# Cross-attention block on one core: reciprocal one step later, spread of the reciprocals behind the next stack fill, context and side tiles all behind the third unit of a step

## The chip, the cores and the metric

The kernel runs on 1 core of a Trainium2 chip. The metric is device time in microseconds of one execution. Engines are called TensorE (PE in the rows), VectorE (DVE), ScalarE (ACT), GpSimd (POOL) and SyncE (SP); SyncE only issues DMAs here.

## What is computed

A transformer cross-attention block over 16 batches, 256 channels, 512 positions, 16 heads of 16 channels, all in float32:

```
q  = layer_norm(x^T + pos);  kv = layer_norm(ctx^T + pos)
Q, K, V = q @ Wq, kv @ Wk, kv @ Wv                  # 16 heads of 16
attn = softmax(Q K^T / sqrt(16)) V                   # per head
r = attn @ Wo + q
out = (gelu(layer_norm(r) @ W1 + b1) @ W2 + b2 + r)^T
```

## The kernel before

Every engine has an instruction list of its own, written out by hand, and waits on semaphores. The first part of the program (to about 1185 us) runs the attention of the 16 batches, the second part the feed-forward layer.

A batch has 16 **steps** s = 0 to 15. Step s treats head group g = s // 4 (4 of 16 heads) and key chunk c = s % 4 (128 of 512 keys). A step has 4 **units** j, one per head of the group. In each unit TensorE makes a score tile for the exponential (`scores`, keys x queries, bank `a_bank`, line 1073) and a score tile for the row maxima (`max_scores`, bank `d_bank`, line 1063), which runs 8 steps ahead (`lead`), so that in steps 8 to 15 it is the next batch's. ScalarE takes the first with an exponential into `probs` (line 675), VectorE reduces the second to its negated maximum (`row_max`, line 803). There are 4 banks of the first kind and 3 of the second, used in turn. Once per step, behind unit `context_after(s)`, TensorE multiplies the values with the probabilities of the step before (`prob_value`, `pv_ps`, line 1084), which must all have been exponentiated.

Other **tiles** stand between units, by two tables from (step, unit) to a list. `A_AT`: transposes of tokens in and out, the projections of keys and queries and the values, all of later batches, taken by ScalarE. `D_AT`: `max`, the transposed maxima of a group, and `wo`, the output projection of the batch before (line 1050, two tiles of six matmuls; VectorE adds the residual, line 835). An entry None leaves a slot in the ring of three banks empty.

Keys and queries are split on GpSimd (`kq_split`, lines 522 and 525) and copied by six DMAs of 128 KB into the **stack** of a head group (`fill_stack`, line 345). `max_scores` of the group's first step waits for it: the stack of group 0 of batch b + 1 is needed at step 8 of batch b.

The attended values of a group go, by ScalarE's `take_pv`, to SBUF and by SyncE's `store_pv` (256 KB, line 351) to memory. When the last group is stored, SyncE loads the sums (`load_ctx`, line 357) and the values (line 362); VectorE takes the reciprocal of the sums (`invert_sums`, line 827) at `INVERT`; SyncE stores it (line 367), waits for that, and loads it spread over the channels (two DMAs of 256 KB, line 371; both in `spread_inverse`). GpSimd's `ctx_split` multiplies (line 532) and splits (538, 541); then `wo` can go. GpSimd's own order in a batch is: copies of the values, `kq_split`, layer norm of tokens, `ctx_split`, `ln_split`, `add_pos`.

`split_max` on VectorE (lines 811 and 813) splits the 128 x 16 maxima of a group into two parts when a group's last maximum is taken, at (3, 3), (7, 3), (11, 3) and (15, 3), for the transposes at (4, 2), (8, 2), (12, 2) and (0, 2).

SyncE issues in the order of its `batch` function and holds everything behind a wait. All its DMAs share one queue.

## Time and profile before

| | us |
|---|---|
| median of 3 runs | 1422.72 |
| lowest and highest | 1415.28, 1424.87 |
| the profiled execution | 1421.83 |
| its span, first to last instruction | 1420.0 |

The profile is of one execution. A view by engine gives the busy time of each; a timeline gives an engine's instructions in order, with what the engine waited for ahead of one in brackets; the chain of waits follows the work that ended last back in time. Names are those of the program without buffer numbers; L803 is line 803. In the trace batch 7 is the one whose first store of attended values is issued at 582.75 us.

### The profile page before, as it was taken

Reading aid. Unit: us, or ns where it says so; the run is one execution under the profiler, and the core shown is the slowest. Engines: PE = TensorE matmul, PEld = TensorE weight load, DVE = VectorE, ACT = ScalarE, POOL = GpSimd, SP = SyncE. Lnnn points to the kernel's source line nnn. Section 1 sums busy time; section 2 is a strip of 40 time slices with the busy share of each in tenths; the row PEclk is TensorE's granted clock in tenths of the full one; section 3 lists DMA queues with packets and bytes.
Section 4 is the critical chain, followed back from the end, with each engine's and each line's share of the span. In section 5 each row is a group of like instructions: output and inputs, shape, how many; then the busy total and the mean of one; then the engine's idle time right before and its main releaser. Section 6 shows DMA issues by size and latency. Waiting matters only on the chain.

```text
span 1420.0 us, 26360 instructions
## 1 busy us (share of the span) xinstructions
PE 1230.4 (87%) x6656; PEld 652.1 (46%) x6656; DVE 950.8 (67%) x1870; ACT 853.7 (60%) x1574; POOL 582.0 (41%) x708
## 2 busy tenths in 40 slices
PE   5798898989898989897989898989897877799998
PEld 4443343444343434343434344434343324588887
DVE  6577776677666677677676776677666744366664
ACT  4166665666565666565566666666565647367664
POOL 4544536263626262626263636262613011221221
PEclk8689998989898989897899898989898978899999
DMA  4825565556555555556455565556555513122121
GB/s 134 149 31 111 110 130 117 107 117 115 120 106 119 107 121 106 120 106 131 80 117 108 117 116 119 107 118 111 106 90 108 107 67 86 65 89 77 71 89 60
DMA packets 75409, 147.77 MB, mean 104 GB/s; under 512 B 15984, under 2 KB 19568, under 8 KB 73328
## 3 DMA queue, kind: packets, MB, share of 16 engines
q1 hardware_dynamic: 70080, 145.27, 48.5%
q10 hardware_dynamic: 5296, 2.11, 0.6%
q8 instruction: 15, 0.25, 0.1%
q14 instruction: 18, 0.15, 0.0%
HBM read 53.49 MB, written 42.47 MB: 68 GB/s over the span
## 4 chain that ended last, share of the span: by engine, by line
PE 50%; DMA 20%; SPq 14%; DVE 5%; issue 5%; ACT 4%; ACTq 2%; POOL 0%; DVEq 0%; POOLq 0%
PE pv_ps L1084 13%; SPq L345 12%; DMA ctx_scratch<-pv_sb 10%; PE d_bank L1063 6%; PE a_bank L1020 6%; PE a_bank L1073 5%; DMA stacks<-parts 4%; PE a_bank L1141 4%; PE d_bank L1050 4%; DMA sums<-ctx_scratch 3%; ACT probs L675 2%; PE pv_ps L1162 2%; PE a_bank L1009 2%; PE d_bank L1162 2%; PE a_bank L1146 2%
## 5 line engine op out<-in xcount | busy, mean ns | idle before, releaser
L803 DVE TENSOR_REDUCE neg_max<-d_bank 128x1 f32<-128x512 f32 x1024 | 647.2, 682 | 190.0 <-PE d_bank L1063 188.5
L675 ACT ACTIVATE probs<-a_bank 128x512 f32<-128x512 f32 x1024 | 551.7, 601 | 227.4 <-PE a_bank L1073 189.5
L1063 PE MATMUL d_bank<-stacks 48*128 48x512 f32 x1024 | 387.7, 487 | 101.3 <-DVE neg_max L803 62.9
L1073 PE MATMUL a_bank<-stacks 50*128 50x512 f32 x1024 | 374.1, 459 | 1.5 <-ACT probs L675 1.2
L1084 PE MATMUL pv_ps<-probs,v_ones 128*32 128x512 f32 x2048 | 307.3, 675 | 41.4 <-ACT probs L675 39.2
L1073 PEld LDWEIGHTS a_bank<-stacks 50*128 50x128 f32 x1024 | 174.8, 200 | 162.5 <-issue 75.5
L1063 PEld LDWEIGHTS d_bank<-stacks 48*128 48x128 f32 x1024 | 177.4, 202 | 141.9 <-DVE neg_max L803 80.4
L560 POOL COPY v_ones<-v_next 128x256 f32<-128x256 f32 x64 | 25.4, 400 | 282.3 <-ACT probs L675 170.6
L1084 PEld LDWEIGHTS pv_ps<-probs,v_ones 128*32 128x32 f32 x2048 | 42.1, 112 | 145.3 <-ACT probs L675 93.4
L735 ACT ACTIVATE stacks<-a_bank,b_col 128x512 fp32r<-128x512 f32 x64 | 44.2, 691 | 69.6 <-PE a_bank L1146 69.2
L1141 PE MATMUL a_bank<-stacks,w_parts 128*128 128x512 f32 x256 | 72.2, 404 | 2.1 <-ACT stacks L723 2.1
L629 POOL COPY r_keep<-r_buf 128x1024 f32<-128x1024 f32 x16 | 20.4, 1272 | 108.5 <-DVE x_in L946 108.5
L1030 PEld LDWEIGHTS a_bank<-w_split_v,ln_parts_k 128*128 128x128 f32 x384 | 50.6, 193 | 30.4 <-issue 13.8
L1050 PE MATMUL d_bank<-ctx_parts,w_split_o 128*128 128x512 f32 x192 | 56.4, 431 | 9.0 <-POOL ctx_parts L541 9.0
L1030 PE MATMUL a_bank<-w_split_v,ln_parts_k 128*128 128x256 f32 x384 | 63.0, 302 | 0.0
L532 POOL TENSOR_TENSOR ctx_raw<-ctx_raw,inv_sum 128x512 f32<-128x512 f32 x32 | 40.2, 1277 | 52.3 <-DMA inv_sum<-inv_scratch 52.3
L827 DVE RECIPROCAL sums<-sums 128x64 f32<-128x64 f32 x16 | 8.8, 553 | 72.0 <-DMA sums<-ctx_scratch 72.0
L1020 PE MATMUL a_bank<-ln_parts_k,w_split_k 128*128 128x512 f32 x192 | 54.3, 420 | 0.2 <-issue 0.2
L1141 PEld LDWEIGHTS a_bank<-stacks,w_parts 128*128 128x128 f32 x256 | 47.4, 191 | 12.6 <-ACT stacks L723 1.3
L1020 PE MATMUL a_bank<-ln_parts_q,w_split_q 128*128 128x512 f32 x192 | 52.6, 410 | 0.0
L823 DVE CAST m_both<-d_bank 32x128 fp32r<-32x128 f32 x64 | 17.7, 276 | 51.9 <-PE d_bank L1040 51.9
L652 ACT ACTIVATE ln_q<-a_bank,vecs 128x512 f32<-128x512 f32 x32 | 24.9, 778 | 45.7 <-PE a_bank L1009 45.6
(112 smaller groups left out, 1695.7 us busy)
## 6 DMA issues: line engine op xcount, KB each, us to landing
stacks<-parts SPq DMA_DIRECT2D x384, 128.0 KB, 4.7
ctx_scratch<-pv_sb SPq DMA_DIRECT2D x64, 256.0 KB
kv_in<-in_ctx_dram SPq DMA_DIRECT2D x16, 512.0 KB, 5.2
x_in<-in_x_dram SPq DMA_DIRECT2D x16, 512.0 KB, 8.9
q_scratch<-ln_q SPq DMA_DIRECT2D x16, 512.0 KB, 6.8
ctx_raw<-ctx_scratch SPq DMA_DIRECT2D x32, 256.0 KB
inv_sum<-inv_scratch SPq DMA_DIRECT2D x32, 256.0 KB
q_res<-q_scratch SPq DMA_DIRECT2D x16, 512.0 KB, 7.4
```

The costliest lines, as they stand in the source:

```text
L345: sp.dma_start(stacks[to:to + D, g, :, :, :].bitcast(F32), parts[rows, kp:qp + 3:qp + 2 - kp, :, :].bitcast(F32)).then_inc(stacked[g], DMA)
L675: act.activation(probs[:, s % 2, j, :], a_tile("sc", b, s, j)[:, :], ACT.Exp, scale=SCALE).then_inc(a_taken, 1)
L735: act.activation(act_hi[i][:, f, :], up_ps[f][:, :], ACT.Gelu, bias=b1_col[:, f:f + 1]).then_inc(gelu_done, 1)
L803: dve.tensor_reduce(neg_max[:, g % 2, column(j ^ 1, c):column(j ^ 1, c) + 1], d_tile("mx", b, q, j)[:, :], AX_X, ALU.max, negate=True).the ...
L1020: m = pe.matmul(ps[:, :], w_split[n][:, w_part, k, cols], ln_parts[n][:, part, k, :], start=(i + k == 0), stop=(i == 2 and k == CT - 1))
L1030: m = pe.matmul(ps[:, 0:C], ln_parts["k"][:, part, k, c * P:(c + 1) * P], w_split["v"][:, w_part, k, :], start=(i + k == 0), stop=(i == 2 ...
L1050: m = pe.matmul(ps[:, :], w_split["o"][:, w_part, k, cols], ctx_parts[:, part, k, :], start=(i + k == 0), stop=(i == 2 and k == CT - 1))
L1063: pe.matmul(ps[:, :], q_rows[:, c * P:(c + 1) * P], k_rows, start=True, stop=True).then_inc(d_made, 1)
L1073: pe.matmul(ps[:, :], k_rows[:, c * P:(c + 1) * P], q_rows, start=True, stop=True).then_inc(a_made, 1)
L1084: m = pe.matmul(pv_ps[32 * j:32 * j + 32, :], v_ones[:, c, head(g, j), :], probs[:, s % 2, j, :], start=(c == 0), stop=(c == KC - 1))
L1141: pe.matmul(up_ps[f][:, :], w1_split[part][:, k, cols], h_hi[:, k, :], start=(k + part == 0), stop=False)
L1162: pe.matmul(down_ps[t][:, :], w2_split[part][:, f, cols], act_hi[i][:, f, :], start=(f + part == 0), stop=False)
```

## The change

Four edits. `INVERT`, VectorE's place for the reciprocal, goes from (3, 1) to (4, 3). On SyncE `spread_inverse` goes from ahead of the store of group 0 to behind the fill of the next batch's group 0, with the load of the residual behind it and both loads of the next tokens together behind that, ahead of the fill of group 1. On TensorE (and ScalarE for its tiles) the context and all side tiles come behind the third unit (j = 2) of a step; where there were two places in a step the tiles now stand together, and the two `wo` go from (9, 3) and (11, 3) to (10, 2) and (11, 2). And VectorE's copy of the maxima becomes a maximum of them with themselves.

```diff
-    A_AT = {(1, 3): [("v", 1, 0)],
-            (2, 2): [("t_in", 2, "k", 0)], (3, 1): [("t_in", 2, "k", 1)],
-            (3, 3): [("t_in", 2, "q", 0)], (4, 2): [("t_in", 2, "q", 1)],
...
+    A_AT = {(1, 2): [("v", 1, 0)],
+            (2, 2): [("t_in", 2, "k", 0)], (3, 2): [("t_in", 2, "k", 1), ("t_in", 2, "q", 0)],
+            (4, 2): [("t_in", 2, "q", 1)],
...
-            (9, 3): [("wo", -1, 0), None], (11, 3): [("wo", -1, 1), None]}
+            (10, 2): [("wo", -1, 0), None], (11, 2): [("wo", -1, 1), None]}
 
     def context_after(s):
-        return 2 if s % 2 == 0 else 1
+        return 2
...
                     if not first:
                         store_pv(b - 1, NG - 1)
                         load_ctx(b - 1)
-                        spread_inverse(b - 1)
                     store_pv(b, 0)
                     if not last:
                         fill_stack(b + 1, 0)
+                    if not first:
+                        spread_inverse(b - 1)
+                    if not first:
+                        load_q(b - 1)
                     if load_more:
                         load(b + 3, "k")
-                    if not first:
-                        load_q(b - 1)
+                        load(b + 3, "q")
                     if not last:
                         fill_stack(b + 1, 1)
                     store_pv(b, 1)
-                    if load_more:
-                        load(b + 3, "q")
...
-                    dve.tensor_copy(max_parts[:, g % 2, 0, :], neg_max[:, g % 2, :]).then_inc(mx_hi, 1)
+                    dve.tensor_tensor(max_parts[:, g % 2, 0, :], neg_max[:, g % 2, :], neg_max[:, g % 2, :],
+                                      ALU.max).then_inc(mx_hi, 1)
...
-                INVERT = (3, 1)
+                INVERT = (4, 3)
```

SyncE in the loop over batches, from the load of the values (L362) to the store of the reciprocals (L367), as a piece of the difference: L351 is the store of group 0, the L345 rows are the six copies of the next batch's stack.

```order
 L362 DMA ctx_raw<-ctx_scratch 128x1x512
+L268 ISA
+L351 ISA
+L351 DMA ctx_scratch<-pv_sb 2x64x512
+L268 ISA x2
+L345 DMA stacks<-parts 16x2x1024 x2
+L345 DMA stacks<-parts 16x2048
+L345 DMA stacks<-parts 16x2x1024 x2
+L345 DMA stacks<-parts 16x2048
 L367 ISA
 L367 DMA inv_scratch<-sums 128x64
```

The store of the reciprocals, its wait and the two loads behind it now come behind the store of group 0 and all six stack copies.

VectorE in the loop at step 3, before: the reciprocal stands behind unit 1's maximum and the first token statistics.

```order
L789 BN_STATS stat_k<-tok_k 128x6 x2
L826 ISA
L827 RECIPROCAL sums<-sums 128x64
L802 REGISTER_ALU
L803 TENSOR_REDUCE neg_max<-d_bank 128x1
```

And at step 4, with the change (lines behind 811 have moved down by one):

```order
L789 BN_STATS stat_q<-tok_q 128x6 x2
L802 REGISTER_ALU
L803 TENSOR_REDUCE neg_max<-d_bank 128x1
L827 ISA
L828 RECIPROCAL sums<-sums 128x64
L802 REGISTER_ALU
L803 TENSOR_REDUCE neg_max<-d_bank 128x1
```

The reciprocal has moved behind six more maxima, the split of the group's maxima and the take of the transposed ones.

TensorE in the loop around the first output projection, before, at step 9: the context (L1084), the last outward transpose, units 2 and 3 and then the projection (L1050).

```order
L1084 MATMUL pv_ps<-probs,v_ones 32x512 x4
L984 REGISTER_ALU
L1009 MATMUL a_bank<-ident,tok_q 128x128 x4
L1073 MATMUL a_bank<-stacks 128x512
L1063 MATMUL d_bank<-stacks 128x512
L984 REGISTER_ALU
L1073 MATMUL a_bank<-stacks 128x512
L989 REGISTER_ALU
L1063 MATMUL d_bank<-stacks 128x512
L1045 ISA
L989 ISA
L1050 MATMUL d_bank<-ctx_parts,w_split_o 128x512 x6
```

And with the change, at step 10: unit 2, the context, and the projection right behind it.

```order
L1074 MATMUL a_bank<-stacks 128x512
L990 REGISTER_ALU
L1064 MATMUL d_bank<-stacks 128x512
L1079 REGISTER_ALU
L1085 MATMUL pv_ps<-probs,v_ones 32x512 x4
L1046 ISA
L990 ISA
L1051 MATMUL d_bank<-ctx_parts,w_split_o 128x512 x6
```

The projection has moved three units and one context later, and context and projection now stand without a unit in between.

## Rows read from the trace of the kernel before

**Rows 1.** The page, first part: busy us, share of the span, instructions.

```profile
PE 1230.4 (87%) x6656; PEld 652.1 (46%) x6656; DVE 950.8 (67%) x1870; ACT 853.7 (60%) x1574; POOL 582.0 (41%) x708
```

**Rows 2.** The span cut by batches: length, busy time by engine, clock, DMA share, GB/s.

```profile
564.20:634.30 70.10, 61.80 (x360) 28.81 (x352) 49.73 (x97) 44.20 (x84) 34.13 (x42) 0.90 0.58 114
634.30:711.40 77.10, 65.51 (x359) 31.04 (x352) 54.70 (x96) 44.26 (x84) 34.02 (x42) 0.85 0.52 104
```

**Rows 3.** TensorE's timeline in batch 7: start, us, instruction, idle before and its releaser.

```profile
577.11 1.39 PE L1063 MATMUL d_bank<-stacks 48*128 48x512 f32 x2 [3.53 <-DVE neg_max L803]
...
578.42 1.94 PE L1084 MATMUL pv_ps<-probs,v_ones 128*32 128x512 f32 x8
...
596.07 1.01 PE L1063 MATMUL d_bank<-stacks 48*128 48x512 f32 x2 [1.95 <-DMA stacks<-parts]
```

**Rows 4.** VectorE's timeline in batch 7.

```profile
575.96 0.55 DVE L827 RECIPROCAL sums<-sums 128x64 f32<-128x64 f32 x1 [4.15 <-DMA sums<-ctx_scratch]
```

**Rows 5.** A stretch behind the first stall, columns as in rows 2.

```profile
577.10:581.80 4.70, 4.69 (x18) 2.09 (x20) 3.76 (x13) 0.96 (x2) 1.67 (x4) 0.50 0.32 103
```

**Rows 6.** TensorE's timeline in batch 7, later: first projection, context of step 12.

```profile
604.71 1.65 PE L1050 MATMUL d_bank<-ctx_parts,w_split_o 128*128 128x512 f32 x6
...
614.75 1.06 PE L1084 MATMUL pv_ps<-probs,v_ones 128*32 128x512 f32 x8
```

**Rows 7.** Chain of waits in batch 7 and in the last batch: start, us, what.

```profile
564.24 9.13 DMA ctx_scratch<-pv_sb
...
573.60 2.33 DMA sums<-ctx_scratch
...
1204.32 4.47 DMA inv_sum<-inv_scratch
```

**Rows 8.** Batch 0: SyncE's store and stack copies, and TensorE's wait.

```profile
95.36 0.69 SPq L351 DMA_DIRECT2D ctx_scratch<-pv_sb  x1
96.29 7.93 SPq L345 DMA_DIRECT2D stacks<-parts  x6
...
108.11 0.50 PE L1063 MATMUL d_bank<-stacks 48*128 48x512 f32 x2 [1.14 <-DMA stacks<-parts]
```

**Rows 9.** SyncE's timeline in batch 7.

```profile
580.86 1.48 SPq L371 DMA_DIRECT2D inv_sum<-inv_scratch  x2
582.75 0.64 SPq L351 DMA_DIRECT2D ctx_scratch<-pv_sb  x1
583.80 8.03 SPq L345 DMA_DIRECT2D stacks<-parts  x6
```

**Rows 10.** A stretch in which only a store of attended values runs, columns as in rows 2.

```profile
566.00:573.00 7.00, 6.66 (x49) 3.16 (x48) 4.92 (x9) 5.68 (x13) 4.47 (x6) 1.00 0.12 40
```

**Rows 11.** GpSimd's timeline: batch 7's last pass on the context, batch 14's first.

```profile
594.74 2.48 POOL L541 TENSOR_TENSOR ctx_parts<-ctx_raw,ctx_parts 128x512 fp32r<-128x512 f32 x2
...
1084.37 2.52 POOL L532 TENSOR_TENSOR ctx_raw<-ctx_raw,inv_sum 128x512 f32<-128x512 f32 x2 [10.69 <-DMA inv_sum<-inv_scratch]
```

**Rows 12.** Landing of the reciprocals' store, all of them; SyncE's spreading loads in batch 14.

```profile
DMA to landing us min/median/max: 3.5/3.8/5.8
...
1078.13 1.27 SPq L371 DMA_DIRECT2D inv_sum<-inv_scratch  x2
```

**Rows 13.** TensorE's timeline in batch 1: stack's arrival and context of step 10.

```profile
176.12 0.71 PE L1063 MATMUL d_bank<-stacks 48*128 48x512 f32 x2 [1.51 <-DMA stacks<-parts]
...
185.84 1.06 PE L1084 MATMUL pv_ps<-probs,v_ones 128*32 128x512 f32 x8
```

**Rows 14.** All instructions of lines 811 and 813: ns min/median/max, first and last start.

```profile
L811 DVE CAST max_parts<-neg_max x64: 164/175/7472, 56.5 to 1156.7; 128x16 fp32r<-128x16 f32 x64
L813 DVE TENSOR_TENSOR max_parts<-neg_max,max_parts x64: 174/176/2297, 57.4 to 1157.6; 128x16 fp32r<-128x16 f32 x64
```

**Rows 15.** Who waited for whom: us in total, times, longest.

```profile
PE pv_ps L1084 <- ACT probs L675: 39.2, 96, 1.4
```

10 rows, old and new, of the table A_AT are left out of this document.

## Prediction

> **What bounds the kernel now.** I read the page first: TensorE is busy 87% of the span, VectorE 67% [rows 1]. So TensorE is nearest to full, and what is to be had is its idle time and its time at half clock. Then the span cut at the stores of the attended values, one batch per stretch: the 13 steady batches from 144.5 to 1062.1 us take 70.6 us on average and 77.1 at most [rows 2]. Then TensorE's own timeline of one batch, the seventh, whose length (70.1 us) is near the mean. It has two stalls. The first, 3.53 us, ends when VectorE takes a score tile again [rows 3]: VectorE had stood 4.15 us at the reciprocal, waiting for the sums to arrive [rows 4], and TensorE fills its three banks and stops. It comes in every batch (3.2 to 3.8 us in batches 1 to 13, 5.5 in batch 14). The second, 1.95 us, waits for the stack of the next batch's first head group [rows 3]; it comes in nearly every batch with 1.2 to 2.2 us. After each the clock is at 0.50 of full (1.2 GHz) for a stretch, after the first until 581.8 us [rows 5]. In it the context's four matmul pairs take 1.94 us, against 1.06 at full clock [rows 3, 6].
>
> I measure from S, the issue of the store of head group 0 (582.75 us in batch 7), and write (step, unit).
>
> **The reciprocal, from (3, 1) to (4, 3).** The chain to it starts at the store of the last head group, 564.24 us: 9.13 us for that store, 2.33 us for the load of the sums, so they are there 11.7 us after its issue [rows 7]. S comes 18.5 us after it; without the 3.53 us stall and the 2.0 us below it would come some 13 us after it. VectorE gets to (4, 3) about half a microsecond past S. The sums are then 1.5 to 2 us early, so this wait goes: -3.5 us a batch (of a small remainder the three banks hide the most). The low clock behind it goes with it: 4.7 us at half rate are 2.35 us of work; some of that stretch is VectorE catching up, so I take -2.0 us, with 1.5 and 2.3 as its ends. The reciprocal's own 0.55 us stays hidden, VectorE being idle a third of the time.
>
> **The stack of the next batch's group 0.** The change takes the two loads of 256 KB that spread the reciprocals from ahead of the store at S, and leaves the store itself ahead of the six stack copies. Do these loads make the stack late? Batch 0 answers: it has none, its store goes out at 95.36, yet the copies take 7.93 us to issue, and TensorE waits until 108.11 us, 12.75 us after the store [rows 8]; in batch 7 it is 13.32 [rows 3, 9]. Other stack fills issue in 5 us. So the store does it: once the fill ahead of it is through, the DMA share is 0.12 for 7 us, two engines of 16 [rows 10]. The whole 256 KB goes through two engines, and the copies behind it have to use these two as well. I expect the stack at S + 12.8. That is half a microsecond less than before, but TensorE is also there 1 us sooner (two context waits of about 0.45 us fewer), so a stall of about 2 us stays, and often its low clock.
>
> The Trainium skill (DMA: Bandwidth & Descriptors, "Why a DMA increments its semaphore by 16 and not by 1", on how many engines) says that a copy is split over the largest number up to 16 that divides the slowest dimension of both its sides. The store's slowest dimension on one side is 2. By that rule too the new order cures nothing here, since the store stays ahead of the copies; the trace agrees, by the share of 0.12.
>
> **The spread reciprocals, behind those copies.** This is the price. Before, the two spreading loads go out 1.9 us before S; GpSimd takes up the context without a wait and is through at S + 14.5; TensorE's first output projection starts at S + 22.0: 7.5 us to spare [rows 6, 9, 11]. After: SyncE is through with the copies at S + 9.1, issues the reciprocals' store at S + 9.4, and it lands behind the stack, at S + 13.5 (3.8 us is its median, 3.5 and 5.8 its ends) [rows 12]. The two loads go out then and need 6.2 us: in batch 14 GpSimd had waited for nothing else, and started 6.24 us after the first was issued [rows 11, 12]. S + 19.7. GpSimd's three passes take 6.1 us: S + 25.8. The projection now stands at (10, 2), behind that unit's context. In batch 1, where the clock stays full, that context ends 10.8 us after the stack's arrival at 176.12, with one projection of 1.65 us in between that now comes later [rows 6, 13]: 9.1 us, so S + 22. TensorE gets there 4 us early at full clock, 1 to 2 us early if the clock was low behind the stack's stall. **This is a new wait in the place of the old one.** From there to the context of step 12 it is 7.6 us (projection 1.65, VectorE's residual and one tile before the fourth next score tile has a bank 1.6, context 1.06, and projection and bank once more): S + 33.4, against S + 32.0 before (614.75) [rows 6]. +1.4 us. With the reciprocals' store and loads at their shortest (3.5, and 5.1 = the second load's 4.47 [rows 7] and 0.6 for the first's issue) the wait ends 1.5 us sooner, at their longest (5.8 and 6.3) 2 us later: 0 to +3.4. I take the middle, since nothing is ahead of the loads. If the wait is long the clock falls again, which costs what it did at the old stall, up to 2.3 us; if short, nothing. +1.1 us.
>
> The loads of the next tokens and of the residual and the fill of group 1 come behind all this: the fill is issued from about S + 18 and lands by S + 30, with step 12 needing it at S + 32; still hidden, with 2 us left. GpSimd's later passes and additions end at S + 38 instead of S + 32, just when the first copy of the values is due, where it used to wait 6 us. No cost, but that cover is used up.
>
> **Context and tiles all behind the third unit.** TensorE waits for ScalarE at the context 39.2 us in all, 96 times, 0.4 us each [rows 15], nearly all at the odd steps, where two units stand between the last exponential and its use. A third unit (0.33 to 0.48 us) covers most. Of seven such waits per batch two stand between S and the stack, where less of them only lengthens the stall, and two more are in the stretch costed above; three remain, 1.3 us, of which I take -1.0. On the other side, context and two tiles in one go (2.2 to 2.9 us) leave VectorE without a new score tile, and its three full banks last 1.9 us. It catches up in the four units behind, which are 1.3 us of TensorE and 2.4 of VectorE, of which only the fourth must wait for a bank. No cost.
>
> **The copy of the maxima as a maximum of two equal operands.** Either takes 0.17 us alone. But the copy once took 7.47 us (in the batch of 77.1 us), the two-operand subtraction never over 2.30 [rows 2, 14]: both are held while GpSimd works, the copy as long as GpSimd makes no pause. So the rare long one goes, -5 us in this profiled execution. At (3, 3) there is a cost: the old stall had put this pair past GpSimd's splitting of keys and queries; now it falls into its last microseconds. Two waits of up to 1.2 us each, half hidden: +0.5 us a batch (0 to 1).
>
> The Trainium skill (SBUF — State Buffer, "Who interferes with whom") says that a VectorE instruction with two SBUF inputs contends with a GpSimd instruction that reads SBUF, just as a copy in a two-port mode does. By it the change removes no contention, and the long one could come again, which would make the sum 5 us less; the subtraction's 2.30 us agrees that it is held at all.
>
> **The sum.** Per batch -3.5 - 2.0 + 1.4 + 1.1 - 1.0 + 0.5 = -3.5 us, times 13 = -46. Batch 14 loses its 5.5 us stall and gains a longer context wait, having fewer tiles before (10, 2): 0. Batch 15: its store and that of the reciprocals now collide, its reciprocal wait shrinks: 0. The long copy: -5. In all -51 on 1421.83 us, the execution's own time beside its span of 1420.0, which is the median (1422.72) but for 0.1%: 1371.
>
> **Rivals.** (A) The context is in time: the loads land sooner, or the low clock behind the stack delays TensorE enough. Then +1.4 + 1.1 becomes 0 to -3.7: 1290 to 1338 us. For it: 7.5 us of slack before; against it: some 12 us of delay. (B) The delay is longer and the kernel slower: the reciprocals' store lands only behind everything on the two clogged engines, and the loads share theirs with three transfers of 512 KB. The other terms sum to -4.9 us; so the point is 4.9 us of delay, GpSimd's passes ending at S + 29.3, 3.5 us later than I have it. At S + 31.5 it is 2.2 us a batch, and 1422 + 29 - 5 = 1446 us. For it: 5.8 us seen for that store behind loads. Against: the engines are drained at S + 13. (C) A swap: the reciprocal still waits at (4, 3), because the rest is faster and brings VectorE there sooner, or the full 2.3 us of new low clock and the longest delay come together: 1395 to 1425.
>
> **Chances.** Forecast, 1339 to 1394: 0.50. (A) 0.24. (C) 0.17. (B) 0.09. This kernel's measurement can tell about 1%, 14 us, from no change: faster 0.78, same 0.13, slower 0.09. The range leaves out the better half of (A) and most of (B): 1316 to 1410.
>
> **What would show it.** The reciprocal waits under 0.5 us. The stack stall stays at 1.5 to 2.5 us and ends 12.8 us after S. GpSimd waits some 10 us for the spread reciprocals, and TensorE 1 to 4 us for the split context at (10, 2). The batches take 66 to 67 us. I am wrong if the stack stall vanishes (then the loads, not the store, had made it), if there is no wait at (10, 2) (A), or if the batches stay at 70 us.

## Result and the profile after

The changed kernel takes 1444.76 us (median of 4 runs, 1440.15 to 1450.92); the kernel before took 1423.8 us beside it (4 runs, 1415.28 to 1438.37). The ratio is 1.019, with a 95% interval of 1.015 to 1.024. The prediction said 1371 us and faster; it is wrong in sign. Ratios here and below leave out runs more than 1.5% above the fastest of the same kernel, so they can differ by 1% from the quotient of the medians.

The page of the profiled run (1440.15 us, span 1438.4), which answers to [rows 1], shows a TensorE that is busier, not idler, at about the same clock (0.919 against 0.900):

```profile
PE 1308.0 (91%) x6656; PEld 708.4 (49%) x6656; DVE 965.8 (67%) x1870; ACT 849.4 (59%) x1574; POOL 582.5 (40%) x708
```

It is no more work, the 6656 matmuls are the same: a score matmul and a maxima matmul start together where both have a bank, and one after the other where the second has to wait, and then their time counts apart. Of the 1024 maxima tiles 852 start within 0.03 us of a score matmul before, 554 after. Next, who waited for whom, for all engines (us in total, times, longest), against [rows 15]:

```profile
PEld d_bank L1064 <- DVE neg_max L803: 123.6, 325, 2.6
...
PEld d_bank L1041 <- DVE neg_max L803: 46.2, 35, 2.5
PE d_bank L1041 <- DVE neg_max L803: 35.2, 23, 6.5
...
PE d_bank L1051 <- POOL ctx_parts L541: 17.1, 4, 7.3
PE d_bank L1064 <- DMA stacks<-parts: 15.9, 3, 8.6
```

Before, the first of these rows read 80.4 us in 48 waits. The wait of the context for ScalarE is down from 39.2 us to 3.1, that of VectorE for the sums from 72.0 to 4.0. In their place stand 325 short waits of the maxima tiles for a bank, and longer ones of the transpose of the maxima (line 1041). Where the time lies is read from TensorE's timeline, by the starts of the contexts (mean us from one context to the next, 13 steady batches; "step 3" begins with the context issued in step 3):

| from the context of step | before | after | difference |
|---|---|---|---|
| 3 (old reciprocal wait) | 8.38 | 3.76 | -4.6 |
| 4 and 5 | 9.14 | 13.14 | +4.0 |
| 7 (old stack stall) and 8 | 11.46 | 7.54 | -3.9 |
| 9 to 12 (output projections) | 17.62 | 19.56 | +1.9 |
| 0, 1, 2, 6, 13, 14, 15 | 24.00 | 27.46 | +3.5 |
| batch | 70.60 | 71.44 | +0.8 |

The contexts of odd steps come one unit later with the change, so by that alone the row of step 3 is a unit shorter (some 0.3 to 0.5 us) and the last row a unit longer; the other rows hold as many even as odd steps.

The stall that was aimed at is gone, that for the stack too, and all of it is given back elsewhere: 13 times 0.84 are 10.9 us, and batch 0 adds 5.2 (67.9 us against 62.7).

**Steps 4 and 5.** VectorE in batch 7, from behind the maximum of step 3's fourth unit on (start, us, instruction, idle before), and TensorE, which is in step 4 by then:

```profile
592.29 0.96 DVE L811 TENSOR_TENSOR max_parts<-neg_max 128x16 fp32r<-128x16 f32 x1
593.28 1.20 DVE L814 TENSOR_TENSOR max_parts<-neg_max,max_parts 128x16 fp32r<-128x16 f32 x1
594.40 0.74 DVE L789 BATCH_NORM_STATS2 stat_k<-tok_k 128x6 f32<-128x256 f32 x2
...
598.56 0.53 DVE L828 RECIPROCAL sums<-sums 128x64 f32<-128x64 f32 x1
```

```profile
595.79 0.28 PE L1041 MATMUL d_bank<-ident,max_parts 128*32 128x128 f32 x1 [1.48 <-DVE neg_max L803]
...
598.69 0.49 PE L1064 MATMUL d_bank<-stacks 48*128 48x512 f32 x1 [0.51 <-DVE neg_max L803]
599.11 1.43 PE L1085 MATMUL pv_ps<-probs,v_ones 128*32 128x512 f32 x8
600.47 2.85 PE L1031 MATMUL a_bank<-w_split_v,ln_parts_k 128*128 128x256 f32 x12
```

The reciprocal no longer waits: the sums landed at 594.59 us, and VectorE comes to it 4.0 us later. The pair of maxima takes 2.16 us instead of 0.35, as GpSimd splits keys and queries until 594.4 us; behind it VectorE has statistics, an aggregate, the reciprocal and the score tiles, and not one gap until 601.5 us. TensorE waits for it, and from 599.7 to 603.1 us the granted clock is 0.50 again. A steady batch has 6.3 us at that clock in steps 4 and 5 with the change, and 6.6 in steps 3 to 5 before.

**The copies.** SyncE's timeline in that batch (it answers to [rows 9]), and GpSimd's context:

```profile
595.65 0.62 SPq L351 DMA_DIRECT2D ctx_scratch<-pv_sb  x1
596.69 7.37 SPq L345 DMA_DIRECT2D stacks<-parts  x6
604.31 1.02 SPq L367 DMA_DIRECT2D inv_scratch<-sums  x1
608.25 1.59 SPq L371 DMA_DIRECT2D inv_sum<-inv_scratch  x2
```

```profile
614.70 2.51 POOL L532 TENSOR_TENSOR ctx_raw<-ctx_raw,inv_sum 128x512 f32<-128x512 f32 x2 [5.85 <-DMA inv_sum<-inv_scratch]
...
618.28 2.54 POOL L541 TENSOR_TENSOR ctx_parts<-ctx_raw,ctx_parts 128x512 fp32r<-128x512 f32 x2
```

With S = 595.65: the reciprocals' store is issued at S + 8.7, the loads at S + 12.6, GpSimd starts at S + 19.1 and ends at S + 25.2. The prediction had 9.4, 13.5, 19.7 and 25.8. But TensorE comes to the projection only at 622.06 (S + 26.4), so it hardly waits.

**The stack of the next batch's group 0.** It lands at S + 12.3 (mean of the steady batches, 12.0 to 12.8; before S + 12.8), but S itself has moved: without the spreading loads ahead of it the store goes out 3.0 us after the start of step 4's context (mean), where it was 4.3. So counted from that context the stack comes 1.8 us sooner (15.3 us against 17.1). Of the 14 waits for it (behind step 7's context, 1.1 to 2.8 us each, 22.2 us) one is left, in batch 14.

**The maximum of two equal operands** (answers to [rows 14]; ns min/median/max):

```profile
L811 DVE TENSOR_TENSOR max_parts<-neg_max x64: 174/178/7699, 56.5 to 1172.4; 128x16 fp32r<-128x16 f32 x64
```

The longest, 7.70 us, is as long as the copy's longest before (7.47), and it stands in batch 0 (107.94 us), where TensorE waits 6.54 us. In all the line takes 59.2 us (32.8 before), since the pair of (11, 3) now lies beside GpSimd's additions and takes up to 4.3 us.

### The profile page after: what moved, and what is told of

Its sections match the earlier page's. It is cut to its first block and busy times, and to the rows that moved or that the text cites. A ratio compares the mean times of both kernels' runs of the same rounds, so it can differ in the third digit from the quotient of the medians.

```text
span 1438.4 us, 26516 instructions
## 1 busy us (share of the span) xinstructions
PE 1308.0 (91%) x6656; PEld 708.4 (49%) x6656; DVE 965.8 (67%) x1870; ACT 849.4 (59%) x1574; POOL 582.5 (40%) x708
## 5 line engine op out<-in xcount | busy, mean ns | idle before, releaser
L675 ACT ACTIVATE probs<-a_bank 128x512 f32<-128x512 f32 x1024 | 539.3, 606 | 226.2 <-PE a_bank L1074 159.1
L1064 PE MATMUL d_bank<-stacks 48*128 48x512 f32 x1024 | 413.9, 490 | 38.9 <-DMA stacks<-parts 15.9
L1074 PE MATMUL a_bank<-stacks 50*128 50x512 f32 x1024 | 350.9, 448 | 7.0 <-ACT probs L675 5.8
L1085 PE MATMUL pv_ps<-probs,v_ones 128*32 128x512 f32 x2048 | 297.0, 654 | 3.2 <-ACT probs L675 3.1
L1031 PEld LDWEIGHTS a_bank<-w_split_v,ln_parts_k 128*128 128x128 f32 x384 | 63.3, 245 | 36.8 <-ACT probs L675 21.8
L836 DVE TENSOR_TENSOR r_out<-d_bank,q_res 128x512 f32<-128x512 f32 x32 | 22.1, 692 | 81.0 <-PE d_bank L1051 81.0
L1051 PE MATMUL d_bank<-ctx_parts,w_split_o 128*128 128x512 f32 x192 | 60.6, 456 | 17.3 <-POOL ctx_parts L541 17.1
L1142 PE MATMUL a_bank<-stacks,w_parts 128*128 128x512 f32 x256 | 73.1, 408 | 1.8 <-ACT stacks L723 1.8
L1051 PEld LDWEIGHTS d_bank<-ctx_parts,w_split_o 128*128 128x128 f32 x192 | 38.6, 216 | 55.2 <-DVE neg_max L803 20.4
L811 DVE TENSOR_TENSOR max_parts<-neg_max 128x16 fp32r<-128x16 f32 x64 | 59.2, 925 | 3.3
L522 POOL CAST parts<-full_k 128x512 fp32r<-128x512 f32 x30 | 18.5, 616 | 101.8 <-DMA stacks<-parts 101.8
L667 ACT ACTIVATE v_next<-a_bank 128x256 f32<-128x256 f32 x64 | 24.5, 384 | 53.3 <-PE a_bank L1031 53.1
```

Source lines behind the costliest of these rows:

```text
L675: act.activation(probs[:, s % 2, j, :], a_tile("sc", b, s, j)[:, :], ACT.Exp, scale=SCALE).then_inc(a_taken, 1)
L811: dve.tensor_tensor(max_parts[:, g % 2, 0, :], neg_max[:, g % 2, :], neg_max[:, g % 2, :], ALU.max).then_inc(mx_hi, 1)
L1031: m = pe.matmul(ps[:, 0:C], ln_parts["k"][:, part, k, c * P:(c + 1) * P], w_split["v"][:, w_part, k, :], start=(i + k == 0), stop=(i == 2 ...
L1051: m = pe.matmul(ps[:, :], w_split["o"][:, w_part, k, cols], ctx_parts[:, part, k, :], start=(i + k == 0), stop=(i == 2 and k == CT - 1))
L1064: pe.matmul(ps[:, :], q_rows[:, c * P:(c + 1) * P], k_rows, start=True, stop=True).then_inc(d_made, 1)
L1074: pe.matmul(ps[:, :], k_rows[:, c * P:(c + 1) * P], q_rows, start=True, stop=True).then_inc(a_made, 1)
```

## Experiments

Eighteen kernels ran besides, two of them the kernel before and the changed kernel again. The kernel before took 1475, 1432, 1437, 1442 and 1448 us (medians) beside them, on other chips than at first, so absolute times are compared within a group of experiments or between kernels whose own runs agree, and the ratio is given where the measurement gave one.

### Which half of the change

e1 is the changed kernel with both tables (tiles and context) as before; e2 is the kernel before with the new tables.

```diff
-            (2, 2): [("t_in", 2, "k", 0)], (3, 2): [("t_in", 2, "k", 1), ("t_in", 2, "q", 0)],
+            (2, 2): [("t_in", 2, "k", 0)], (3, 1): [("t_in", 2, "k", 1)],
...
-            (10, 2): [("wo", -1, 0), None], (11, 2): [("wo", -1, 1), None]}
+            (9, 3): [("wo", -1, 0), None], (11, 3): [("wo", -1, 1), None]}
...
-        return 2
+        return 2 if s % 2 == 0 else 1
```

> The changed kernel with TensorE's context and all side tiles back at their old places (the two tables and context_after); late reciprocal, new order of the copies and the two-operand maximum stay. Bank theory (four units in a row exhaust the three banks of maxima tiles, the fourth waits some 0.4 us and the context queues behind it, 325 such waits and 123.6 us in the changed kernel): the waits go, the reciprocal's stall stays gone, 1345 to 1375 us. Port theory (the two-operand maximum held by GpSimd is the cost): the places don't matter, 1430 to 1445 us. Late-copies theory (the spread reciprocals behind the stack fill are the cost): the output projection, now earlier again, waits 3 to 5 us, 1420 us or more.

Measured: 1408.68 us (1404.71 to 1417.03), ratio to before 0.957 (0.950 to 0.965), before at 1475.

> The kernel before with only the places changed (both tables and context_after). Bank theory: slower than before although ScalarE is waited for less, 1445 to 1480 us, with some 300 short waits of TensorE's weight loads for VectorE's maxima. Port theory and late-copies theory: no slower than before, 1390 to 1425 us, since the 39 us of waits at the context go.

Measured: 1506.64 us (1504.53 to 1525.19), ratio 1.022 (1.015 to 1.029). So the new places lose on either base, and the later reciprocal with the new order gains. But e2 is no price of the places by themselves: in its trace the plain copy at (7, 3) is held 6.6 to 7.2 us in 11 of the 13 steady batches (in one before), which are 77.2 to 79.4 us long, and the two others take 71.4 and 69.6 us, about as long as before. In e1 TensorE waits 63.1 us in 15 times for the split context: the wait that was forecast is there once the places are the old ones.

e3 puts the context ahead of the third unit's maxima tile, e4 takes the plain copy back.

```diff
-                    dve.tensor_tensor(max_parts[:, g % 2, 0, :], neg_max[:, g % 2, :], neg_max[:, g % 2, :],
-                                      ALU.max).then_inc(mx_hi, 1)
+                    dve.tensor_copy(max_parts[:, g % 2, 0, :], neg_max[:, g % 2, :]).then_inc(mx_hi, 1)
```

```diff
-                            if nb < left:
-                                max_scores(b + nb, nq, j)
                             if j == context_after(s):
...
+                            if nb < left:
+                                max_scores(b + nb, nq, j)
```

> The changed kernel with the context of a step put between the third unit's two score tiles, ahead of its maxima tile, instead of behind it; all else as changed. Bank theory: the wait for a bank now comes behind 1.0 us of context work and is covered, 1370 to 1400 us. Port theory and late-copies theory: nothing changes, 1440 us.

Measured: 1459.61 us (1447.24 to 1469.58), ratio 0.992 (0.987 to 0.997) where e4 has 0.983: no gain. The context no longer queues behind a waiting tile, but the maxima matmul then comes without a score matmul beside it; that this takes the gain is argued, not shown.

> The changed kernel with the plain copy of the maxima back in place of the maximum of two equal operands. Port theory: the 59.2 us that line 811 takes in the changed kernel fall to the 32.8 us of before, 1415 to 1430 us. Bank theory: both forms are held by GpSimd alike, within 8 us of the changed kernel, 1435 to 1450 us.

Measured: 1447.15 us (1444.6 to 1451.37), ratio 0.983 (0.976 to 0.990), the changed kernel's own time. The form of the operation doesn't matter, copy or maximum of two operands: the copy is held as well (up to 4.3 us in the steady batches, 7.74 in batch 0).

### The kernel before varies by itself

> The kernel before, once more, to have its rows beside those of the next runs: the first four experiments' runs of it took 1475 us, 3.6% more than its 1424 us. If the long copy of the maxima makes this difference, the copies of the maxima total over 80 us here (against 32.8 before) with several of over 5 us in the steady batches, and their batches are 5 to 7 us longer than the others, while the others stay at 70 us. If it is the clock or the memory, all batches are longer alike, by 2 to 4 us, and the granted clock is below 0.90 or the loads and stores of the chain to the reciprocal are longer than 9.1 and 2.3 us.

Measured: 1442.19 us (1436.83 to 1450.8), while the same kernel's other runs on that chip lie between 1396.7 and 1461.7. The copies total 67.5 us (I had expected over 80), the clock is 0.900 as before, and five of the 13 steady batches have a copy of 6.9 us or more at (7, 3). Two such batches and two without (columns as in [rows 2]):

```profile
432.10:507.60 75.50, 65.21 (x354) 30.68 (x352) 54.78 (x96) 44.34 (x85) 34.00 (x42) 0.86 0.53 106
507.60:578.80 71.20, 63.29 (x354) 29.35 (x352) 49.21 (x96) 44.24 (x85) 34.10 (x42) 0.88 0.55 112
578.80:654.40 75.60, 65.43 (x356) 30.76 (x354) 54.85 (x96) 44.29 (x85) 34.01 (x42) 0.86 0.52 106
654.40:725.60 71.20, 63.30 (x354) 29.34 (x352) 49.20 (x96) 44.23 (x85) 34.10 (x42) 0.88 0.55 112
```

A held copy costs its batch some 4 to 6 us, and how many there are differs from one execution to the next. That this makes the whole difference between the chips is not shown, as no profile was taken where it took 1475.

> The changed kernel, once more, beside runs of the one before and the next two. If the loss against before belongs to the new places, the ratio to before depends only on how slow before is here: at 1424 us for before it is 1.02 again, at 1475 us it is 0.98 to 1.0, since the two-operand maximum and the later reciprocal leave the changed kernel less open to what slows the other. If instead both slow down alike, the ratio stays 1.02 and the time is 1500 us where before takes 1475.

Measured: 1447.32 us (1443.12 to 1452.02). The changed kernel is steady (1445, 1447); it is the kernel before that moves, so what the change is worth depends on that kernel's execution: it is 1.5% slower beside 1424 us (medians), 1.1% beside 1432, level with the 1442 and 1448 of the later groups, and beside 1475 e4, which takes the same time, is faster. What stays in every group is that the forecast gain of 51 us isn't there.

### One place at a time, both waits still in

e7 takes back the context's place alone (the last line of e1's diff), e8 the tiles' places alone.

> The change with one thing undone: the context at the odd steps is back behind the second unit, the tiles stay behind the third. Theory 1 (context and tiles in one go empty VectorE, the units run behind them in a row, and the fourth's maxima tile waits for a bank, some 0.3 us a step): 8 odd steps get back 0.2 to 0.4 us each, less the wait for ScalarE there (0.4 us each), so 0 to -1.5 us a batch, 1425 to 1447 us where the changed kernel takes 1447. Theory 2 (the tiles' places at steps 3 to 5 crowd VectorE): no difference beyond 1%, since the tiles stay. The waits of the maxima tiles for VectorE (123.6 us after) fall below 90 by theory 1, stay above 105 by theory 2.

Measured: 1445.45 us (1437.64 to 1451.13).

> The change with the other thing undone: all tiles (transposes, projections, maxima, output projections) are back at their old places, the context stays behind the third unit of every step. Theory 2 (two tiles in one go at steps 3, 5 and 7, and two at 3 beside the held pair of maxima, crowd VectorE): most of the 2.5 us a batch by which the old places beat the new ones is got back: 1410 to 1425 us where the changed kernel takes 1447. Theory 1 (the context behind the third unit alone makes the fourth unit's tile wait): half or less of it, 1425 to 1440 us. The output projections stand at (9, 3) and (11, 3) again and wait for the split context 3 to 4 us a batch, as with all old places.

Measured: 1434.27 us (1428.07 to 1440.0). Neither gives back what both together give (1409): in e7 the wait for the split context rises from 17.1 to 32.9 us, in e8 to 73.1. One wait hides the next, and the parts don't add while they are there. Where e8 lies above e1 can be seen: steps 9 to 12 take 23.86 us of a steady batch against 21.22, and the clock is at 0.50 for 11.0 us of steps 9 to 11 against 3.4.

### The reciprocal alone, and another order of the copies

e9 is the kernel before with `INVERT = (4, 3)` and nothing else.

> The kernel before with the reciprocal at (4, 3) alone; SyncE's order, the tiles, the context and the copy of the maxima stay. By the prediction's reason for moving the spread reciprocals this alone gives back what it takes: the wait at the reciprocal goes (3.5 us a batch and 2.0 us of low clock), but the spreading loads, which wait for the reciprocal and its landed store, now hold up the store of group 0 and the six stack copies behind it by some 5 us, so the stack's stall grows from 2 to 6 or 7 us: 1410 to 1450 us where before takes 1430. If the later reciprocal is worth its 5.5 us whatever stands behind it, 1350 to 1375.

Measured: 1430.3 us (1425.77 to 1436.05), ratio 1.001 (0.997 to 1.005). The later reciprocal is worth nothing by itself. Step 3 is 4.5 us shorter than before, and it is given back twice: 2.6 us in steps 4 and 5, where the pair at (3, 3) is held as in the change, and 2.5 in steps 7 and 8, where the stack copies now stand behind the wait for the reciprocals' store (65.6 us in 15 waits behind step 7, against 22.2 in 14). The copy at (7, 3) is also held 4.0 to 6.9 us in 10 of the 13 steady batches; what that hold costs is not separated. e10 puts the copies ahead of both:

```diff
                         store_pv(b - 1, NG - 1)
                         load_ctx(b - 1)
+                    if not last:
+                        fill_stack(b + 1, 0)
                         spread_inverse(b - 1)
                     store_pv(b, 0)
-                    if not last:
-                        fill_stack(b + 1, 0)
```

> The kernel before (its tiles, context and plain copy) with the reciprocal at (4, 3) and SyncE's order turned once more: the six stack copies first, then the spread reciprocals, then the store of group 0. Theory: the old places are the good ones (the changed kernel with them took 1409), and what is left there is GpSimd's late context, 63 us of TensorE's waits at (9, 3), because the reciprocals stand behind copies that share two engines with the store. With the copies ahead of the store they issue in 5 us, the reciprocals' loads start some 6 us sooner, and both the stack's stall and the wait at (9, 3) go: 62 to 66 us a batch, 1330 to 1375 us. Rival: the store of group 0, now last, makes its readers late or the copy of the maxima at (7, 3) is held for 7 us in more batches (GpSimd's context falls on it again, as before): 1380 to 1430 us, with copies of over 5 us in five batches or more.

Measured: 1370.3 us (1366.83 to 1374.5), ratio 0.961 (0.952 to 0.969). The stall for the stack is gone in the steady batches; steps 7 and 8 take 7.54 us, against 13.95 in e9.

### Maxima that GpSimd doesn't hold

e11 is e10, and e12 the changed kernel, with the maxima split by three reductions (the last sums the maximum and its negated rounded value, side by side in a buffer):

```diff
-                    dve.tensor_tensor(max_parts[:, g % 2, 0, :], neg_max[:, g % 2, :], neg_max[:, g % 2, :], ALU.max)
...
+                    dve.tensor_reduce(neg_max[:, g % 2, :, 1:2].bitcast(F32R), neg_max[:, g % 2, :, 0:1], AX_X, ALU.max, negate=True)
+                    dve.tensor_reduce(max_parts[:, g % 2, 0, :], neg_max[:, g % 2, :, 0:1], AX_X, ALU.max)
...
+                    dve.tensor_reduce(max_parts[:, g % 2, 1, :], neg_max[:, g % 2, :, :], AX_X, ALU.add)
```

> The same with the maxima split by three reductions (the value rounded, its negative, and the sum of maximum and rounded value) in the place of a copy and a subtraction. If the holding is of copies and two-operand forms only, none of these takes over 0.5 us anywhere, no batch is 6 us longer than its neighbours, and the spread of the times falls from 3% to under 1%: 10 to 40 us less than the run with the copy. If GpSimd holds every VectorE instruction alike, single reductions of 1 to 7 us show at the same places and the time is the same within 1%.

Measured: 1354.36 us (1351.09 to 1358.05), ratio 0.950 (0.941 to 0.958): 16 us less than e10. In the profiled executions the steady batches are equal (66.63 us against 66.67): steps 4 and 5 are 3.1 us shorter, and the wait for the split context takes it (63.6 us in all against 35.1). Of the 16 us, 9.4 are in batch 0.

> The changed kernel with the maxima split by the same three reductions, nothing else. This prices the held pairs at (3, 3), (7, 3) and (11, 3) of the changed kernel: its copy line takes 59 and 73 us in two executions where 64 free ones would take 11. By the theory that the held pairs crowd VectorE at steps 3 to 5 and 11 to 12, 1 to 3 us a batch come back: 1405 to 1435 us where the changed kernel takes 1447. By the theory that the bank waits alone cost the time, 1440 to 1455 us, since VectorE has slack elsewhere and the reductions are one instruction more each time.

Measured: 1424.98 us (1416.73 to 1431.7), 22 us under the changed kernel's 1447; ratio 0.998 (0.993 to 1.003). Line 811 of e12, then its wait for the split context in all and in batch 7 (against 17.1 us in 4 waits after):

```profile
L811 DVE TENSOR_REDUCE neg_max<-neg_max x64: 170/171/174, 56.5 to 1152.3; 128x16 fp32r<-128x16 f32 x64
```

```profile
PE d_bank L1053 <- POOL ctx_parts L541: 65.3, 16, 7.6
```

```profile
604.61 1.64 PE L1053 MATMUL d_bank<-ctx_parts,w_split_o 128*128 128x512 f32 x3 [3.81 <-POOL ctx_parts L541]
```

Not one of the 64 was held: 174 ns at most beside the same GpSimd work, where the two-operand form took up to 7699. The Trainium skill (SBUF — State Buffer, "Who interferes with whom") says that reductions never contend with GpSimd on this chip; the trace agrees. Without the hold, steps 4 and 5 are 3.9 us shorter (13.14 to 9.22), and steps 10 to 12 are 4.4 us longer (15.35 to 19.78), since TensorE now comes to the projection early and waits for GpSimd. Net, a steady batch gains only 1.0 us (70.46 against 71.44), and batch 0 alone 9.5 (58.4 against 67.9), of 23 us between the two profiled executions.

### What the places and the order cost by themselves

e13 is e11 with the output projections later, so that hardly anything is left of either wait (9.1 us in 2 for the split context). It is the base of the next ones.

```diff
-            (9, 3): [("wo", -1, 0), None], (11, 3): [("wo", -1, 1), None]}
+            (11, 1): [("wo", -1, 0), None], (13, 1): [("wo", -1, 1), None]}
```

> The last fast version (before's places, reciprocal at (4, 3), stack copies first, maxima split by reductions: 1354 us) with the two output projections moved from (9, 3) and (11, 3) to (11, 1) and (13, 1). There TensorE waited 63.6 us in 16 batches at (9, 3) for GpSimd's context, and stands 10.7 us in step 9 where 6.1 us of work is. Some 5.5 us of work now lie ahead of the first projection: the wait goes, and with the low clock behind it 3 to 4.5 us a batch: 1295 to 1320 us. If something else is late behind it (the fill of group 2 or 3, the copy of the values), 1330 to 1354.

Measured: 1308.19 us (1305.67 to 1310.27), ratio 0.917 (0.910 to 0.925). This is the fastest version, 8% below the kernel before. On it, one part at a time: e14 the context behind every third unit (`return 2`), e15 the tiles of ScalarE's banks (`A_AT` of the change), e17 both, and e18 SyncE's order of the change:

```diff
+                    store_pv(b, 0)
                     if not last:
                         fill_stack(b + 1, 0)
                     if not first:
                         spread_inverse(b - 1)
-                    store_pv(b, 0)
```

> The run above with the context behind the third unit of every step, and nothing else: the price of that part alone, in a kernel with no held copy and no wait for GpSimd's context. The prediction priced it at -1.0 us a batch (three waits for ScalarE less) and no cost: 13 us less than the run above. The theory of the fourth unit's bank: 8 odd steps give back the wait for ScalarE (0.4 us) and pay 0.3 to 0.4 us for a bank, so within 1% of the run above; where a tile stands at the old place behind another unit it may cost up to 1 us a batch more.

Measured: 1311.71 us (1300.14 to 1312.93): no difference in the medians. The profiled execution is the fastest of the five (1300.14), and its steady batches are 1.1 us shorter than e13's (62.41 against 63.55), with 3 us more in batch 0, 2 in batch 14 and 4 in batch 15; whether the others have this gain is not known.

> The same run with the tiles of the four ScalarE banks (transposes, projections, values) at the changed kernel's places, all behind the third unit, and nothing else. The prediction priced it at nothing. The theory that two tiles in one go at steps 3, 5 and 7 and one behind every third unit leave VectorE without work and then crowd it: 1 to 3 us a batch, 13 to 39 us more than the run above. If what cost the time in the changed kernel was only the held pair at (3, 3) and the wait for the split context, under 1% of difference.

Measured: 1344.73 us (1334.77 to 1350.31): +36.5 us.

> The fastest version (1308 us) with both parts of the change that move TensorE's work: context and the tiles of ScalarE's banks all behind the third unit. The tiles alone cost 36 us there, the context alone nothing (1312). If the two costs only add, 1340 to 1350 us. If bunching is the mechanism (a context and one or two tiles in one go starve VectorE, and the units run behind them one after another are held to its pace), context and tiles together are worse than the sum: 1350 to 1375 us, and the waits of the maxima tiles for VectorE are over 100 us (38 and 47 us with one or the other at its old place, 75 with the tiles alone moved).

Measured: 1343.72 us (1337.41 to 1350.5): +35.5 us, no more than the tiles alone. My expectation that bunching both would be worse than the sum is wrong. In the profiled executions the 13 steady batches are 2.5 us longer than e13's in e15 (66.02 against 63.55) and 1.3 in e17, where 18 of its 37 us lie in batches 0, 14 and 15.

> The fastest version (1308 us) with SyncE's order of the change: store of group 0, stack copies, spread reciprocals, then the loads. This prices the order alone, with before's places. The prediction kept the stack's stall of 2 us in it and put GpSimd's context at S + 26; the projections now stand late enough. A stall for the stack of about 2 us in every batch and its low clock: 1.5 to 3 us a batch, 1328 to 1347 us, and the stack line shows 35 to 40 us in 16 waits against 24.9 in 15. If the order costs nothing, 1308 within 1%.

Measured: 1333.66 us (1326.9 to 1341.17): +25.5 us. The stacks are waited for 31.5 us in 25 times against 24.9 in 15, and the split context 25.8 in 15 against 9.1 in 2. By the place of the waits, those for the stack of group 0 (behind step 7) are 13 with 8.5 us here, 0.3 to 0.7 us each in the steady batches, and none in e13; 8.6 us are the program's start in every run, and the rest waits behind step 11 for the stack of group 1. In the profiled executions a steady batch is 1.65 us longer than e13's, and batch 14 alone 9.4 us.

> The changed kernel with both new waits taken away: maxima split by reductions (1425 us so), and the output projections at (11, 2) and (13, 2) in place of (10, 2) and (11, 2), where TensorE waited 65.3 us for GpSimd's context in 16 batches. If the prediction's other terms are right (-3.5, -2.0, -1.0), this is its rival A with no price for the pair: 62 to 65 us a batch, 1310 to 1345 us. If the places cost 2 to 3 us a batch by themselves, 1345 to 1380 us, and the difference to the first of these runs is that price and the order of the copies.

Its diff to e12 is in the same line of the table: (11, 2) and (13, 2) for (10, 2) and (11, 2). Measured: 1366.77 us (1360.94 to 1369.94), 58.6 us above e13. The places (35.5) and the order (25.5) measured apart sum to 61.0: in the totals the account closes. In the steady batches it closes less well: 1.3 and 1.65 us measured apart stand against 4.0 (67.59 against 63.55), so a part of the agreement comes from the first and last batches. e16 still waits 21.4 us in 14 times for the split context.

The tiles' mechanism shows at the values' tile of step 1, with the same work in both kernels. First e13 (tile behind the fourth unit), the matmuls from step 1's context to the next:

```profile
587.96 1.06 PE L1088 MATMUL pv_ps<-probs,v_ones 128*32 128x512 f32 x8
...
589.62 0.98 PE L1034 MATMUL a_bank<-w_split_v,ln_parts_k 128*128 128x256 f32 x6
...
591.42 1.06 PE L1088 MATMUL pv_ps<-probs,v_ones 128*32 128x512 f32 x8
```

Then e15 (tile behind the third unit), TensorE, and in a second fence its weight loads:

```profile
611.11 1.06 PE L1088 MATMUL pv_ps<-probs,v_ones 128*32 128x512 f32 x8
...
612.53 0.98 PE L1034 MATMUL a_bank<-w_split_v,ln_parts_k 128*128 128x256 f32 x6
...
615.19 0.64 PE L1088 MATMUL pv_ps<-probs,v_ones 128*32 128x512 f32 x4
```

```profile
614.75 0.18 PEld L1067 LDWEIGHTS d_bank<-stacks 48*128 48x128 f32 x1 [0.54 <-DVE neg_max L804]
```

Between context and values' tile there are two units in e13 and one in e15; behind the tile come three and four. The four fill the banks faster than VectorE empties them (0.63 us a score tile, one unit of TensorE 0.33), and one waits 0.54 us: 4.08 us instead of 3.46. These waits are, in all, 37.7 us in 108 times in e13, 47.5 in 113 in e14, 75.4 in 193 in e15 and 118.1 in 290 in e17. They are not lost one for one: e17 has 43 us more of them than e15, and the same time.

## Why the prediction was wrong

**The reciprocal, -3.5 and -2.0: the wait right, the clock not.** The wait at the sums fell from 72.0 to 4.0 us, and the step with it is 4.6 us shorter. The -2.0 for the low clock is not there in the changed kernel: the 0.50 came back one step later and as long (6.3 us in steps 4 and 5). It is there without the held pair (0.2 us of it in e12). And VectorE came to the reciprocal at S + 2.9, not half a microsecond past S, which is already the queue of the next point.

**The copy of the maxima, +0.5: wrong in size, the first failure.** The prediction had the place and the durations: the pair takes 0.96 and 1.20 us at (3, 3), where two waits of up to 1.2 us stood in it. It took half of that as hidden. But it priced the pair alone, not the queue of VectorE behind it, into which the same change puts the reciprocal. Freed of the hold, steps 4 and 5 are 3.9 us shorter (e12), and in e11 against e10, with the old places, 3.1. That is the term at its place: +3 to +4 us a batch. Taken away alone it gives back only 1.0 us of a steady batch in e12 and nothing in e11, because the wait for the split context stands behind it. Batch 0, to which the sum gave no term, loses 9.5 us by the hold. The -5 us for the rare long hold has a wrong reason. In the profiled execution no steady batch has one of over 4.3 us, but none has in e4 either, with the plain copy; it is not the form that removed it. And the trace shows a two-operand instruction held 7.70 us, so "over 2.30 us never" was only where its start had fallen. The rule of the Trainium skill that the prediction quoted (SBUF — State Buffer, "Who interferes with whom"), that an instruction with two SBUF inputs contends with a GpSimd instruction that reads SBUF, says that this form is open to the hold too, and the trace agrees with it rather than with my reading of 64 instructions.

**Context and tiles behind the third unit, "no cost" and -1.0: wrong, the second failure.** The waits for ScalarE went (39.2 to 3.1 us). The context's -1.0 a batch may be right: e14's medians show nothing (1311.7 against 1308.2), its profiled steady batches 1.1 us less. It is the "no cost" of the tiles that fails: they cost 36 us in all on a base without the two waits, 2.5 us a steady batch alone (e15) and 1.3 together with the context (e17). The prediction's sentence that VectorE "catches up in the four units behind" compared one burst with three banks; it left out that the next burst comes one step later, and that a tile's place decides how many units run in a row behind it.

**The spread reciprocals, +1.4 and +1.1: mechanism right, hidden here.** Each time of its chain came within 0.9 us. The wait for the split context shows in e12 at 65.3 us (4.1 a batch, the upper end of the forecast's 1 to 4 us), and hardly in the changed kernel, because the two failures above make TensorE late by more than this wait. Steps 10 to 12 are 4.4 us longer in e12 than in the changed kernel, which is more than the 2.5 forecast.

**The stack, a stall of 2 us kept: wrong, in the change's favour.** The stack's arrival was forecast well (S + 12.8, measured 12.3), and the sentence that the store ahead of the copies makes them slow holds: ahead of it, in e10, they issue in 5.4 to 6.0 us, behind it in 7.4 to 8.3. What failed is "the new order cures nothing": the prediction counted from S and left S where it was, but without the spreading loads ahead of it S comes 1.3 us sooner after step 4's context. So the loads, by holding the store back, had made most of the stall, as the prediction's own sign of being wrong says. That TensorE is late in the changed kernel is not the reason: in e12 and e16 it takes 12.5 us from step 4's context to step 7's, where it took 12.1 before, and one and two waits are left behind step 7; in e18, with the old places, they are 0.3 to 0.7 us in the steady batches. Steps 7 and 8 are 3.9 us a batch shorter, a gain that the sum did not have, and the loss is still there. The fill of group 1, which the prediction had hidden "with 2 us left", lands at S + 29.2 as it said. It is waited for once TensorE is in time: 22.5 us in 12 steady batches of e16, which is most of that run's 37.5 us for the stacks. Here is the wait for group 0 in e18, batch 7:

```profile
557.33 0.72 PE L1066 MATMUL d_bank<-stacks 48*128 48x512 f32 x2 [0.41 <-DMA stacks<-parts]
```

And the longest for group 1 in e16, batch 8, which ends 30.5 us behind S:

```profile
661.43 0.81 PE L1066 MATMUL d_bank<-stacks 48*128 48x512 f32 x2 [2.87 <-DMA stacks<-parts]
```

**The rivals.** (B) was on the right side, with 1446 us, by a mechanism that did not happen: GpSimd ended at S + 25.2, not S + 29.3. The right number there is chance. No rival had VectorE as the engine that takes the gain.

The sum can't be closed from these terms. By the table, a batch has -4.6 at the reciprocal, +4.0 in steps 4 and 5 (forecast +0.5, and -2.0 for the clock), -3.9 at the stack (forecast 0), +1.9 in steps 9 to 12 (forecast +2.5) and +3.5 in the rest, where the new places are the main thing that changed, forecast at -1.0 for the whole batch; some 0.3 to 0.5 us of it is the shift of the contexts. But the places cost 1.3 us a steady batch in e17 and not 3: there their loss elsewhere is partly got back in steps 8 to 13, which here hold the projections' wait. Why e8, with the context moved, takes 25 us more than e1, and e14 nothing more than e13, is not settled; what is seen is only that in e8 the clock stays low longer behind the wait for the split context. Nor is what decides, in the kernel before, when a held copy is let go. Started 0.3 us into the first of GpSimd's two casts (line 538), it ends with the second cast in most batches (0.86 us, as at 313.51 us), and at 665.70 us, from the same place, only at GpSimd's pause, eight instructions further (7.47).

## What to carry over

Take out one wait only after asking which waits stand behind it on the same stretch: here the reciprocal, the stack behind it, the held pair and the split context hid one another, and removing the first alone gave 0 (e9), all four 8% (e13). An instruction's price on an engine with a queue is what the queue behind it costs, so read on to the engine's next gap, and don't stop at the duration. When an event serves as the zero of a forecast (here S), ask whether the change moves it. And spread a producer's other work evenly between the tiles of a consumer that has only a few banks of lead.

## What the hardware showed

A VectorE instruction of 128x16 elements that takes 0.17 us alone was held beside GpSimd's passes up to 7.97 us as a copy (e10), 7.96 us as a maximum of two operands (e1) and 2.30 us as a subtraction of two (before). The long holds last over several GpSimd instructions: the 7.70 us of the changed kernel end with the last of a row of seven. The same maxima taken by reductions were never held (170 to 174 ns in e12, 158 to 175 in e11, 64 each). The runs of each other kernel lie within 0.4 to 1.5% of each other, with reductions or without (e13 0.4%, e10 0.6%, e3 1.5%), where the kernel before spans 1397 to 1462 us on one chip.
